# Who makes the second remainder of the first half of an LSTM state: VectorE or GpSimd

**Trace summary.** How to read it: one execution, slowest core, us unless ns; L and a number is a source line. 1 busy time by engine, 2 the same in 40 slices (tenths; PEclk the granted TensorE clock), 3 DMA queues, 4 the chain that set the end, 5 groups by cost and what they waited for, 6 DMA issues and landing times.

```text
span 2506.3 us, 168661 instructions
## 1 busy us (share of the span) xinstructions
PE 2350.2 (94%) x78753; PEld 2089.3 (83%) x78753; DVE 1868.9 (75%) x8102; ACT 499.9 (20%) x2178; POOL 36.7 (1%) x20
## 2 busy tenths in 40 slices
PE   4699999999999999999999999999999999999997
PEld 2388888888888888888888888888888888888886
DVE  3167777777778777777777777777777777777776
ACT  2211211212121122121121221212211111222111
POOL 3200000000000000000000000000000000000000
PEclk8799999999999999999999999999999999999999
DMA  9900000000000000000000000000000000000000
GB/s 378 356 9 13 13 5 12 13 13 13 13 11 7 13 13 13 13 13 9 8 13 13 13 13 13 7 11 13 13 13 13 11 7 13 13 13 13 9 8 7
DMA packets 30629, 72.88 MB, mean 29 GB/s; under 512 B 10756, under 2 KB 10976, under 8 KB 28904
## 3 DMA queue, kind: packets, MB, share of 16 engines
q1 hardware_dynamic: 25176, 51.18, 6.1%
q10 hardware_dynamic: 4496, 10.65, 1.1%
q0 software_dynamic: 256, 0.26, 0.0%
HBM read 53.67 MB, written 8.39 MB: 25 GB/s over the span
## 4 chain that ended last, share of the span: by engine, by line
PE 74%; DVE 20%; DMA 2%; issue 2%; POOL 1%; ACT 1%; ACTq 0%; DVEq 0%
PE ps_rec L523 57%; PE ps_prep L442 8%; PE ps_y L442 7%; DVE xw L696 6%; DVE ps_ada L701 4%; DVE w_sb L708 3%; DVE h_sb L723 2%; DVE gates L713 2%; DMA xw<-in_L_cond_Wh_dram 2%; DVE h_sb L718 1%; DVE h_sb L727 1%; PE ps_ada L442 1%; DMA w_sb<-in_L_cond_W_dram 1%; PE ps_ada L504 1%; POOL xw L290 0%
## 5 line engine op out<-in xcount | busy, mean ns | idle before, releaser
L523 PE MATMUL ps_rec<-wh_parts,h_sb 128*32 128x256 bf16 x49152 | 1449.8, 273 | 91.9 <-DVE h_sb L727 85.7
L523 PEld LDWEIGHTS ps_rec<-wh_parts,h_sb 128*32 128x32 bf16 x49152 | 1225.2, 97 | 301.0 <-DVE h_sb L727 218.3
L696 DVE STREAM_TRANSPOSE xw<-ps_rec 128x256 f32<-128x256 f32 x1024 | 469.2, 458 | 304.2 <-PE ps_rec L523 275.6
L442 PE MATMUL ps_prep<-pool_region,wx_sb 128*32 128x128 f32 x16384 | 502.4, 273 | 1.0 <-issue 0.7
L358 ACT ACTIVATE gates<-ps_ada 128x64 f32<-128x64 f32 x1024 | 229.2, 224 | 1369.0 <-DVE ps_ada L701 1350.7
L442 PEld LDWEIGHTS ps_prep<-pool_region,wx_sb 128*32 128x32 f32 x16384 | 453.4, 110 | 5.2 <-issue 3.6
L701 DVE TENSOR_REDUCE ps_ada<-xw 128x64 f32<-128x256 f32 x1024 | 435.2, 425 | 17.6
L361 ACT ACTIVATE ps_turn<-gates 128x16 f32<-128x16 f32 x1024 | 191.8, 187 | 531.3 <-DVE gates L713 531.3
L718 DVE SCALAR_TENSOR_TENSOR h_sb<-gates,ps_turn 128x16 f32<-128x16 f32 x1024 | 188.6, 184 | 129.5 <-ACT ps_turn L361 129.5
L723 DVE TENSOR_TENSOR h_sb<-h_sb 128x16 f32<-128x16 f32 x1024 | 199.6, 195 | 35.5
L727 DVE TENSOR_TENSOR h_sb<-h_sb 128x16 f32<-128x16 f32 x1024 | 192.2, 188 | 17.4
(11 more groups left out here) (90 smaller groups left out, 608.8 us busy)
## 6 DMA issues: line engine op xcount, KB each, us to landing
w_sb<-in_L_cond_W_dram SPq DMA_DIRECT2D x16, 2048.0 KB, 23.2
out_dram<-w_sb SPq DMA_DIRECT2D x256, 32.0 KB, 2.3
x_sb<-in_x_dram SPq DMA_DIRECT2D x248, 32.0 KB, 2.5
xw<-in_L_cond_Wh_dram ACTq DMA_DIRECT2D x4, 1024.0 KB, 13.4
wx_sb<-in_L_cond_Wx_dram ACTq DMA_DIRECT2D x4, 1024.0 KB, 12.4
pool_region<-in_L_cond_W_dram SPq DMA_DIRECT2D x1, 1024.0 KB, 6.4
wx_sb<-in_L_cond_base_up_dram ACTq DMA_DIRECT2D x1, 1024.0 KB, 27.1
down_sb<-in_L_cond_base_down_dram ACTq DMA_DIRECT2D x1, 1024.0 KB, 22.7
```

The lines of the kernel that those rows point to most:

```text
L442: last = nc_mm(dst[cols], weights[:, cols], rhs, start=start, stop=stop, tile_position=(0, GROUP * g))
L523: last = nc_mm(ps_rec[nh][GROUP * j:GROUP * j + GROUP, 0:GATES * HU], h_bits[:, c, :, 1], rhs[:, :, u0:u0 + HU], start=(first and w == 0), ...
L696: nc.vector.transpose(xw[par][:, nh, :, :, s:s + LEAD], ps_rec[nh][:, 0:GATES * HU]).then_inc(turn_done[nh], 1)
```

**Old kernel.**

- time, median of 3: 2510.31 us
- profiled execution: its time, its span: 2508.11 us, 2506.3 us
- PE busy, share: 2350.2 us, 94%
- DVE busy: 1868.9 us, 75%
- ACT busy: 499.9 us, 20%
- POOL busy: 36.7 us, 1%, 20 instructions
- L727 DVE `rest2`, mean of 1024: 188 ns
- L332 ACT cast in the set-up, 4 of them: 1897 ns each
- chain that ended last: PE 74%, DVE 20%, DMA 2%, issue 2%, POOL 1%, ACT 1%
- one mid-run step, start of its recurrence to the next: 1503.39 to 1507.98 us

**Task.**

```python
# x: (8, 512, 512); a residual low-rank-conditioned MLP, then a residual LSTM over t
x = x + _L0_cond_ref(x, cond_1024, ...)
xW = jnp.einsum('ntd,dg->ntg', x, Wx) + b
def step(carry, xw_t):
    prev_h, prev_c = carry
    a = xw_t + prev_h @ Wh                      # (8, 512) @ (512, 2048), fp32
    i = sigmoid(a[:, :H]); f = sigmoid(a[:, H:2*H]); o = sigmoid(a[:, 2*H:3*H])
    g = tanh(a[:, 3*H:])
    next_c = f * prev_c + i * g
    next_h = o * tanh(next_c)
    return ((next_h, next_c), next_h)
# 512 steps, each needing the h of the one before
x = x + swapaxes(hs, 0, 1)
```

**Modification.** VectorE no longer makes `rest2` of half 0. GpSimd does so in a loop of its own over the 512 steps, with the same operands, waiting for the same semaphore `h_rest[0]` and raising the same `h_ready[0]`. Everything else on VectorE keeps its order; half 1's `rest2` stays there, and so do both of the set-up.

```diff
@@ block.gpsimd, after the split of Wh
+            def remainder2(t, nh):
+                pool.wait_ge(h_rest[nh], t + 2)
+                nc.gpsimd.tensor_tensor(rest2[nh], rest1[nh], rest1_hi[nh], ALU.subtract).then_inc(h_ready[nh], 1)
+
+            for t in range(T):
+                remainder2(t, 0)
@@ block.vector, step
                 hidden(t, 0)
                 remainder1(t, 0)
                 products(t, 1)
-                remainder2(t, 0)
                 cell(t, 1)
                 hidden(t, 1)
                 remainder1(t, 1)
```

**Outcome.** About level: a run takes 0.48% more time than it did.

| | before | after |
|---|---|---|
| time, median of 6 runs | 2509.97 us | 2518.61 us (2516.97 to 2523.26) |
| ratio, 95% interval | | 1.0048 (1.0037 to 1.0058) |
| span of the profiled execution | 2506.3 us | 2517.5 us |
| TensorE's start, after the start of half 0's first remainder | 0.50 us | 0.55 us |
| 96 matmuls of a step, first start to modelled end | 2.83 us | 2.80 us |

The change run again beside the kernel before gave 1.0045, and the profiled executions differ by 11.2 us. The loss is thus some 9 to 12 us, 0.3 to 0.5 per cent.

A forecast was written before the change was run, and what follows sets the result against it. The prediction took the loop from one step's h to the next as the bound; a start later by about 0.06 us in each of 512 steps adds 31 us, giving 2541 us, range 2507 to 2615.

The forecast's parts named there:

- The place of the change: End of the h-to-h loop: the moved operation is its last link, TensorE starting 0.05 us after it ends.
- The start on GpSimd: After `rest1` of half 0: GpSimd would begin near 1503.16, no later than VectorE, with 0.07 to 0.08 us of hand-over.
- No gain from the freed VectorE slot: VectorE between half 1's products and cell: freed time worth almost nothing, the cell starting at the same moment.
- The length on GpSimd: Half 0's `rest2` on GpSimd: 0.13 to 0.33 us against 0.18, likeliest 0.24; start slips by about 0.06 us.
- Every delay of half 0 counts: TensorE's start of a step: whatever the moved operation gains or loses counts in all 512 steps, 512 x 0.06 = 31 us.
- Memory contention: GpSimd's operation reads two strided inputs while VectorE uses the same memory; reason for a fixed part up to 0.30 us.

**Why the prediction had the direction and missed the size.**

**The main cause.** The kernel became slower, 2518.61 us against 2509.97, ratio 1.0048, because half 0's second remainder takes 222 ns on GpSimd where it takes 182 on VectorE, and it is the last link before TensorE starts a step. With GpSimd's operation cut to one column (194 ns), all waits and hand-overs unchanged, the kernel took 2507.18 us beside 2505.62: no measurable loss. TensorE's start slips by 0.05 us (0.040 of length, 0.008 of a later start on GpSimd; the hand-over to TensorE is 0.05 from either engine); 0.02 of that falls into time in which TensorE waited for half 1 anyway, and the step grows from 4.590 to 4.617 us. Over 511 intervals that is 13.8 us; in the two profiled executions 2.1 us fewer in unusually long steps and a set-up shorter by 0.5 us bring it to the 11.2 us by which the spans differ.

**The place of the change: right.** It said that the loop over h bounds the kernel, that TensorE's side work fits inside, and that the moved operation ends right before TensorE starts. The chain of waits of a step after the change goes through GpSimd's operation: 0.07 us of hand-over, 0.23 of the operation, 0.04 to TensorE, then the matmuls.

**The start on GpSimd: right.** It put the start at the moment at which VectorE began, from a hand-over of 0.07 to 0.08 us in the set-up. Both start 0.27 us after the first remainder does (0.274 and 0.266 in the median), because on VectorE the operation had stood behind half 1's products.

**No gain from the freed VectorE slot: right.** Half 1's cell needs the products just before it; it starts 0.38 us after half 0's first remainder in both kernels, and VectorE is merely idle longer before it, 35.0 us in all against 17.6.

**The length on GpSimd: slightly too long.** The forecast took 0.24 us, from a fixed part between 0.10 and 0.30, where 0.222 was measured; its slip of 0.06 us was 0.049. The two lengths measured, 194 ns for one column and 222 for 16, give about 1.9 ns a column and 0.193 us fixed, nearly twice the 0.101 us of a memset of one element. The Trainium skill's GPSIMD Engine Reference, section 3.1 on elementwise work, puts the per-instruction cost down to two software dispatches and a join of eight cores. The trace agrees that most of so small an operation is fixed, 0.193 of 0.222 us; how that part divides no run here shows.

**Every delay of half 0 counts: wrong, and the step that failed.** The forecast charged the whole slip, 512 x 0.06 = 31 us. Measured, 0.05 us of slip cost 0.027. In the same text it had half 1's remainder ready at 1504.35 and TensorE wanting it at 1504.38, and called that just in time; the hand-over to TensorE, the 0.05 us that it had itself read for half 0, was not added. With it half 1 arrives at about 1504.40, 0.02 us too late, and is the one that TensorE waits for.

That half 1 binds is shown. With half 0's second remainder left out, TensorE started 0.225 us earlier in its step in the mean, its 37th matmul, the first that needs half 1, still came 1.50 us after the start of half 0's first remainder, as before, and the kernel took 2503.5 us beside 2505.62 (ratio 0.9992, 0.9982 to 1.0002), where 0.225 us a step would be 115 us. With half 1's second remainder moved to GpSimd instead, the step grew by 0.075 us and the kernel took 2544.25 us beside 2505.62: nearly all of 0.047 of later start and 0.032 of length. The size of the slack is in the matmuls of the kernel before: the 37th and the 41st start 0.021 us later in all than the regular distance of 0.109 us has them; after the change they are on that distance.

Of the 31 us, 512 x 0.021 = 11 us were this slack and 512 x 0.011 = 6 us the slip that was too large; 14 us are left, as the step shows. The forecast used the balance of the halves only to cap a gain, and not to discount a loss.

**Memory contention: named as a reason for a longer operation, and not the cause here.** In the changed kernel VectorE's operations have the lengths of before. A GpSimd operation of 16 columns that nobody waits for, at nearly the same moment, beside an unchanged VectorE, gave 2510.8 us beside 2508.91 (ratio 1.0006, 0.9997 to 1.0015). Nor does VectorE make GpSimd's operation long: the same kind of operation on tiles of its own took 218 to 219 ns in 8 steps in which VectorE was idle beside nearly all of it, against 222 for the moved one. Whether the 3 to 4 ns between are contention or the other operands was not tried.

**What to carry to other kernels.**

Where one engine waits for two producers in turn, work out the arrival of both at the consumer, hand-over included, before you price a delay: up to the slack a delay is free (0.021 us here), and beyond it the price was one to one (0.049 us of slip, 0.027 of step). Moving a dependent small operation to another engine replaces one length and one start by others; the start can be free if the operation stood behind something else on its old engine, and is not where it followed its producer directly. An experiment that removes an operation altogether is the quick way to see which of two arrivals binds. The profile's chain of waits did not tell: in the kernel before it too went through half 0's second remainder and then through all 96 matmuls in one piece, though half 1 set the step.

**What the runs showed of the hardware that was not expected.**

A GpSimd operation can slow a VectorE operation, or be slowed by it, depending on tens of nanoseconds. A spare GpSimd operation of 16 columns that started 0.04 us before half 1's cell on VectorE came with a cell of 0.206 us instead of 0.175, and the kernel was 0.6% slower (2520.47 us beside 2505.62). The same operation started together with another VectorE operation on two inputs in the same memory was itself longer, 256 ns instead of 219, and the kernel's time did not change measurably. In the changed kernel GpSimd's operation runs from 1501.37 to 1501.59 and starts inside VectorE's products (1501.26 to 1501.45); the cell starts at 1501.48 inside GpSimd's. The cell keeps its 0.175 us, and GpSimd's 222 ns are close to the 218 to 219 that the spare operation took with VectorE idle.

The Trainium skill's page SBUF — State Buffer, section "SBUF: two separate sides", says that a VectorE instruction with two inputs in SBUF and a GpSimd instruction that reads SBUF exclude each other, the first to start holding the shared access for its whole instruction. Two of the three cases agree that one of the two is delayed, but the cell was delayed by 0.031 us and not by the 0.18 that GpSimd's operation still ran. The third, an overlap of 0.11 us with no delay, does not agree with a hold over the whole recorded length either.

A second wait in front of a GpSimd operation, on a semaphore raised long before, came with a start 0.07 us later (0.344 us after the first remainder's start in the median, against 0.275 when that wait was taken off GpSimd and given to ScalarE). What GpSimd does in that time no run shows.
